# Decoder layer on one core: the third sequence's keys and queries projected in attention's prologue, and a barrier that does not drain GpSimd

### What is the reference?

```python
x = x + mamba2(layernorm(x), ...)                       # 32 x 100 x 256
x = x + xattn(layernorm(x), ctx, ctx, mask, Wq, Wk, Wv, Wo)
x = x + ffn(layernorm(x), Wg, W1, W2)                   # top 2 of 8 experts

def xattn(queries, keys, values, mask, Wq, Wk, Wv, Wo):
    q = einsum('bsd,hdk->bhsk', queries, Wq)
    k = einsum('bsd,hdk->bhsk', keys, Wk)
    v = einsum('bsd,hdk->bhsk', values, Wv)
    attn = einsum('bhsk,bhtk->bhst', q, k) / sqrt(DK)
    attn = where(mask == 0, -inf, attn)
    p = softmax(attn, axis=-1)
    o = einsum('bhst,bhtk->bhsk', p, v)
    return o.transpose(0, 2, 1, 3).reshape(...) @ Wo.T

def ffn(x, Wg, W1, W2):
    topk_scores, topk_idx = top_k(x @ Wg, 2)
    topk_probs = softmax(topk_scores)
    h = silu(einsum('nc,ech->enh', x, W1))
    return einsum('ne,enc->nc', combine, einsum('enh,ehc->enc', h, W2))
```

### What does the change do?

The prologue projects the keys and queries of sequence 2 on TensorE, with their copies on ScalarE and the subtractions that give the low parts on VectorE, ahead of the maxima of sequence 0; the first turn of the loop leaves them out. The products for those first maxima go to the four score banks in turn instead of the two shared banks, and wait only for the maximum four heads earlier. The block of attention ends without the drain of GpSimd.

```diff
--- before.py
+++ after.py
@@ -877,6 +877,10 @@
 
         max_t = psum[0:NH, O, NG * L:NG * L + L]
 
+        def max_bank(n, h):
+
+            return SCORE + h % 4 if n == 0 else KV + (h + 1) % 2
+
         def score_pairs(banks):
 
             return banks.rearrange("p (j q) -> p j q", q=QW)[:, :, 0:2 * L]
@@ -885,7 +889,7 @@
 
             return type(m) is not int or 0 <= 2 * m + p + k < SEQS
 
-        block = ctx.enter_context(nc.Block())
+        block = ctx.enter_context(nc.Block(no_gpsimd_drain=True))
 
         @block.sync
         def _(sp):
@@ -988,8 +992,10 @@
             def project_k(m, p):
                 n = at(m, p)
                 pe.wait_ge(p_clo, n + 1)
-                if n >= 2:
+                if n >= 3:
                     pe.wait_ge(v_max, NH * (n - 1))
+                if n == 2:
+                    pe.wait_ge(v_klo, 2 * KD)
                 if n == 1:
                     pe.wait_ge(act_v, NC)
                 for k in range(KD):
@@ -1021,14 +1027,15 @@
                 for h in heads:
                     if h == 0:
                         pe.wait_ge(kq_in[p], 16 * TURNS * (m + 1))
-                    if h < 2 and n == 0:
-                        pe.wait_ge(v_klo, 2 * KD)
+                    if n == 0:
+                        if h >= 4:
+                            pe.wait_ge(v_max, h - 3)
                     elif h < 2:
                         pe.wait_ge(act_v, NC * n + 2 + h)
                     else:
                         pe.wait_ge(v_max, NH * n + h - 1)
                     r, j = h // 2, h % 2
-                    pe.matmul(psum[0:L, KV + (h + 1) % 2, 0:CP], queries[p][:, r, j * L:(j + 1) * L],
+                    pe.matmul(psum[0:L, max_bank(n, h), 0:CP], queries[p][:, r, j * L:(j + 1) * L],
                               keys[p][:, r, :], start=True, stop=True).then_inc(pe_max, 1)
 
             def max_transpose(m, p):
@@ -1109,6 +1116,9 @@
                 project_k(0, 1)
                 norm_transposes(0, 1)
                 project_q(0, 1)
+                project_k(1, 0)
+                norm_transposes(1, 0)
+                project_q(1, 0)
                 max_scores(0, 0, range(NH))
                 max_transpose(0, 0)
 
@@ -1116,11 +1126,12 @@
                 nxt = after(m, p, 1) if has(m, p, 1) else None
                 prv = after(m, p, -1) if has(m, p, -1) else None
                 aft = after(m, p, 2) if has(m, p, 2) else None
-                if aft:
+                ahead = has(m, p, -1)
+                if aft and ahead:
                     project_k(*aft)
                     norm_transposes(*aft)
                 scores(m, p, 0)
-                if aft:
+                if aft and ahead:
                     project_q(*aft)
                 scores(m, p, 1)
                 if nxt:
@@ -1245,16 +1256,20 @@
                 norm_copy(0, 1)
                 queries_high(0, 1)
                 split_context(1, 0)
+                key_copy(1, 0)
+                norm_copy(1, 0)
+                queries_high(1, 0)
 
             def sequence(m, p):
                 nxt = after(m, p, 1) if has(m, p, 1) else None
                 prv = after(m, p, -1) if has(m, p, -1) else None
                 aft = after(m, p, 2) if has(m, p, 2) else None
-                if aft:
+                ahead = has(m, p, -1)
+                if aft and ahead:
                     key_copy(*aft)
                     norm_copy(*aft)
                 exps(m, p, 0)
-                if aft:
+                if aft and ahead:
                     queries_high(*aft)
                 exps(m, p, 1)
                 if nxt:
@@ -1371,7 +1386,9 @@
                     if h == 0 and has(m, p, -1):
                         dve.wait_ge(pe_maxt, n)
                     dve.wait_ge(pe_max, NH * n + h + 1)
-                    dve.tensor_tensor_reduce(out=scored[h % 2][:], in0=psum[0:L, KV + (h + 1) % 2, 0:CP], in1=bias_row[:],
+                    if n == 0 and h >= 2:
+                        dve.wait_ge(v_max, h - 1)
+                    dve.tensor_tensor_reduce(out=scored[h % 2][:], in0=psum[0:L, max_bank(n, h), 0:CP], in1=bias_row[:],
                                              scale=1.0, scalar=-3e38, op0=ALU.add, op1=ALU.max,
                                              accum_out=row_max[:, h:h + 1]).then_inc(v_max, 1)
 
@@ -1410,6 +1427,8 @@
                 key_low(0, 1)
                 queries_low(0, 1)
                 normalize(1, 0)
+                key_low(1, 0)
+                queries_low(1, 0)
                 maxima(0, 0, range(NH))
                 place_shift(0, 0)
 
```

### Where does the old version spend its time?

The page is one execution under the profiler, slowest core; times in us unless marked ns, Lnnn a source line. Parts: engine busy times, 40 slices in busy tenths (PEclk is TensorE's granted clock), DMA queues, the critical chain, the costliest instruction groups (busy, mean ns, idle before and its releaser), DMA issues. The chain is left out here.

```text
span 1265.8 us, 28065 instructions
## 1 busy us (share of the span) xinstructions
PE 1157.5 (91%) x9931; PEld 944.0 (75%) x9931; DVE 832.3 (66%) x2718; ACT 598.5 (47%) x1234; POOL 407.6 (32%) x352
## 2 busy tenths in 40 slices
PE   4899999999967999999999999999999628999995
PEld 2566667766655888888888888888888426899994
DVE  5788888888645677777677686776777432444442
ACT  2665667656522445545445455455545212444441
POOL 1134344343441022113224233133231521444443
PEclk9899999999976999999999999999999958999998
DMA  4899980000027877886867977877966369444442
GB/s 133 188 198 197 204 174 1 1 1 1 1 69 165 203 168 196 213 195 188 230 154 199 241 183 209 197 185 205 231 173 159 96 236 386 79 81 76 77 74 32
DMA packets 171453, 189.92 MB, mean 150 GB/s; under 512 B 56553, under 2 KB 158902, under 8 KB 171318
## 3 DMA queue, kind: packets, MB, share of 16 engines
q1 hardware_dynamic: 150806, 166.50, 53.1%
q0 software_dynamic: 12304, 14.10, 6.9%
q10 hardware_dynamic: 8208, 7.53, 2.2%
HBM read 123.66 MB, written 91.09 MB: 170 GB/s over the span
## 5 line engine op out<-in xcount | busy, mean ns | idle before, releaser
L1374 DVE CUSTOM_DVE_ANT_0 scored<-psum_c,bias_row 100x362 f32<-100x362 f32 x512 | 263.4, 534 | 89.6 <-PE psum_c L1031 80.0
L1220 ACT ACTIVATE probs<-psum_c 121x800 f32<-121x800 f32 (+1 forms) x192 | 160.9, 838 | 75.2 <-PE psum_c L1056 75.2
L1031 PE MATMUL psum_c<-keys,queries 96*100 96x362 f32 x512 | 177.1, 375 | 8.8 <-DMA queries<-query_turn 7.3
L1052 PE MATMUL psum_c<-queries,keys 96*121 96x256 f32 (+1 forms) x768 | 160.6, 290 | 0.0
L296 PE MATMUL psum_m<-u_t,w_in 128*128 128x400 f32 x320 | 129.0, 538 | 8.6 <-DVE acc L543 8.6
L2040 POOL DMA_INDIRECT out<-y,x x57 | 88.2, 1547 | 144.1 <-DMA out<-y,x 113.0
L1056 PE MATMUL psum_c<-shift,shift_w 116*121 116x400 f32 (+1 forms) x384 | 133.4, 348 | 0.8 <-DVE shift L1383 0.8
L1052 PEld LDWEIGHTS psum_c<-queries,keys 96*121 96x121 f32 (+1 forms) x768 | 129.9, 184 | 1.7
L1031 PEld LDWEIGHTS psum_c<-keys,queries 96*100 96x100 f32 x512 | 83.0, 167 | 47.2 <-DVE row_max L1374 27.2
L1293 POOL TENSOR_TENSOR ctx_lo<-ctx_raw,ctx_hi 128x724 fp32r<-128x724 f32 x32 | 55.9, 1748 | 170.6 <-ACT ctx_hi L1184 170.6
L543 DVE SCALAR_TENSOR_TENSOR acc<-psum_m,conv_w,acc 128x396 f32<-128x396 f32 x144 | 88.6, 625 | 25.8 <-ACT acc L408 22.1
(11 more groups left out here) (222 smaller groups left out, 2636.0 us busy)
## 6 DMA issues: line engine op xcount, KB each, us to landing
keys<-key_turn SPq DMA_DIRECT2D x96, 362.0 KB, 5.6
slot_scratch<-in_empty SPq DMA_DIRECT2D x3, 8643.0 KB, 94.1
w_f<-split_scratch SPq DMA_DIRECT2D x8, 2048.0 KB, 18.0
key_turn<-k_hi SPq DMA_DIRECT2D x32, 362.0 KB, 4.9
key_turn<-k_lo SPq DMA_DIRECT2D x32, 362.0 KB, 6.3
ctx_raw<-in_ctx_t SPq DMA_DIRECT2D x32, 361.0 KB, 6.4
queries<-query_turn SPq DMA_DIRECT2D x192, 50.0 KB, 6.2
ws_raw<-in_w SPq DMA_DIRECT2D x16, 512.0 KB, 6.8
```

The lines of the kernel that those rows point to most:

```text
L1031: pe.matmul(psum[0:L, KV + (h + 1) % 2, 0:CP], queries[p][:, r, j * L:(j + 1) * L], keys[p][:, r, :], start=True, stop=True).then_inc(pe_m ...
L1052: pe.matmul(out[:, QW * j:QW * (j + 1)], keys[p][:, 2 * g + j, cols], queries[p][:, 2 * g + j, :], start=j == 0, stop=False)
L1220: act.activation(probs[pr][0:rows, c, :].rearrange("p (a b) -> p a b", b=2 * L), score_pairs(psum[0:rows, first:first + 2, :].rearrange("p ...
L1374: dve.tensor_tensor_reduce(out=scored[h % 2][:], in0=psum[0:L, KV + (h + 1) % 2, 0:CP], in1=bias_row[:], scale=1.0, scalar=-3e38, op0=ALU. ...
```

### What were the times without the change?

| | before |
|---|---|
| median of three runs | 1264.16 us (1263.1 to 1266.99) |
| the profiled execution's own time | 1267.57 us |
| its span | 1265.8 us |
| TensorE busy with matmuls | 1157.5 us, 91% |
| VectorE busy | 832.3 us, 66% |
| ScalarE busy | 598.5 us, 47% |
| GpSimd busy | 407.6 us, 32% |
| mean granted TensorE clock | 0.958 of full speed |

### What happened to the run time?

New time over old: 0.9958, so close to no change.

The changed kernel took 1259.3 us (median of 20 runs, 1256.3 to 1263.39) against 1265.32 us (20 runs, 1260.34 to 1268.68) for the kernel before: a ratio of 0.9958, 95% interval 0.9948 to 0.9968, or 5.3 us less. The profiled execution took 1263.01 us, its span was 1261.2 us, and the mean granted TensorE clock 0.961. Busy times hardly moved, with TensorE at 1158.1 us.

A forecast was written before the change was run, and what follows sets the result against it. The prediction took TensorE's waits to bound two stretches, the barrier after attention and attention's prologue. Its sum was 1264.2 - 4.3 - 2.0 = 1257.9 us; it predicted 1258.0 us, between 1254.5 and 1261.5.

The forecast's parts named there:

- the barrier behind attention: End of attention's block: without the wait for the last scatters to land, it opens near 1010.1 us, some 4.3 us gained.
- the new prologue: Prologue of attention: maxima end 2 us late, but 3.9 us of key projection go and 1 us is saved; about 2 gained.
- That the gain at the barrier reaches the end: After both stretches: TensorE is nearly always busy between them, so what either saves should reach the end undiminished.
- The landing of the key store: Prologue: key copies wait for the second sequence's key store, issued at 379.72 us, 6.3 us to land, so until 386.0.
- the key projection between the first maxima and the scores: Prologue: the 3.9 us from this projection at 394.97 us up to the scores are gone.
- Four score banks for the maxima: Prologue: maxima start near 389 us, run back to back near 0.5 us each, some 8 us instead of 10.5.
- The prediction's own case for a slower kernel: Stores land some 4 us later, prologue loses 2 us, barrier awaits another transfer and gains nothing: 1266 us; slower 0.04.

### Why the total was right and both of its parts were wrong

The kernel became 5.3 us faster (0.9958, interval 0.9948 to 0.9968) because the barrier behind attention gave 8.5 us and the new prologue took 2.0 us back. With the barrier alone changed the kernel took 0.9933 of its time (0.9918 to 0.9949), with the prologue alone changed 1.0016 (1.0003 to 1.0028). The prediction had 4.3 and 2.0 us gained; its sum of 6.3 came near by luck, because one error covered most of the other.

**The barrier: right in direction, half the size, and not for the landing alone.** The change takes the drain, an instruction that held GpSimd's sequencer, out of the block's end. The prediction took the start of the last scatter in the timeline for its issue, held that the block's end waits for the scatters to land, and let the barrier open half a microsecond after GpSimd had executed the last one. Adding an instruction that makes GpSimd execute its scatters before a barrier without the drain shows that state: the engine then idles 3.76 us around the barrier where it had idled 8.26. So 4.5 us were held behind the execution, near the 4.3 forecast, but the landing is the smaller part of them: in the trace of before the last scatter left the engine at 1009.5 us and had landed at 1011.2, and the drain ended only at 1014.1, 2.9 us later, with no transfer under way. With the prologue alone changed, and the drain in place, it was 2.9 us again. What the drain does in that time no run here shows; the near hit of this term is luck.

With neither the drain nor that instruction GpSimd idles only the 0.30 us between two scatters: in the changed kernel the other engines passed the barrier at 1011.4 us of the span, while two scatters of attention were executed only at 1012.61 and 1013.90. GpSimd's arrival at the barrier does not say that the work issued to it is done, so the other engines' routing of the last tokens ran beside those scatters, worth 3.5 us more. What ends the wait now is the last store of the residual, for which SyncE waited 0.9 us at the barrier. The trace of before had the early arrival: GpSimd's sequencer, the part that takes instructions from the program, stood in the drain from 1003.5 us, with four scatters still to be executed, and SyncE, the last of the other engines, arrived at 1005.3. In the changed kernel TensorE went on 0.36 us after SyncE's arrival; the same behind 1005.3, in place of 1014.44, makes 8.8 us, an estimate from these rows, and 8.5 us were measured. The Trainium skill, in GPSIMD Engine Reference, section 2.1 Instruction dispatch, describes GpSimd's sequencer as pushing instructions onto a queue that the cores read; the scatters executed behind the open barrier agree with that.

**That the gain at the barrier reaches the end: right.** From the last sequence's maxima to the end the profiled executions take 272 to 274 us without the drain and 279 to 281 with it. The prologue's loss went through attention as well: 2.2 us at the second sequence's maxima, 2.0 us at the last's.

**The landing of the key store: mis-sized.** The prediction saw that the third sequence's key copies must wait until the second's store has emptied the buffer that both use, but put that store by the kernel's median, 6.3 us from issue to landing. In the prologue it is issued behind nine loads of keys and queries and one of context on the same queue, and it landed 7.9 us after its issue in the changed kernel and 8.2 to 9.0 us after it in three more executions with this prologue. The trace of before had this store too: SyncE's next load of keys waits for this store and is issued at 388.31, 8.6 us after the store's issue at 379.72. With buffers of their own for the third sequence, and so no wait for the store, the maxima started 3.6 us earlier and attention ended 3.9 us earlier in the trace than in the changed kernel, 1.8 us earlier than before the change (all counted from a copy early in attention that the change does not reach): without that wait the new prologue gains in attention about what was forecast, with it it loses.

**TensorE's clock: missing from the prediction.** It priced the query projection at full clock and took the key projection between the first maxima and the scores as 3.9 us that would simply go. In both kernels TensorE idles in the prologue (before, 7.33 us ahead of the first maxima; in the changed kernel 2.9 us ahead of the third key projection and 4.07 us behind it), and from these idle stretches to the end of the maxima the granted clock is 0.50, the 1.2 GHz level. So the third sequence's query projection took 2.03 us, where the second's, at full clock, took 1.14. Behind the maxima, before, the key projection took up most of the time at half clock: the clock was back at 1.00, 2.4 GHz, 4.2 us after they had ended. With that projection gone from there, the scores and the value projection ran at half clock in its place, until 7.5 us after the maxima. The stretch from the first score that waits for the shift to the first product for the second sequence's maxima took 7.0 us against 4.9, although it holds less work; the prediction's terms make it 3.9. These 3.1 us are the largest part of what the prologue missed; the key copies came 1.2 us later than forecast, and the query projection took 0.8 us more. That the clock comes back later because the key projection is gone is not shown: in three more executions with the new prologue it was back 4.3 to 6.0 us after the maxima, and the stretch took 5.6 to 6.3 us.

With products that nothing reads in the idle stretches the clock stayed at 1.00, the stretch took 4.1 us, and attention ended 2.5 us earlier in the trace than in the changed kernel. The Trainium skill, in TensorE: Matmul & The Clock Gate, Part 1, says that the throttled state is the default and activity releases it; these rows agree.

**Four score banks for the maxima: right.** The sixteen maxima ran 0.46 us apart and took 7.3 us in place of 9.8. It was spent on the later start: they began 6.0 us later and ended 3.6 us later than before, against 4 and 2 forecast (the forecast's own terms add up to 4.9 us for the start).

The prediction's own case for a slower kernel had the prologue losing 2 us, as it did, through a store that lands 4 us later than priced; the store landed 1.6 to 2.7 us later, and the lower clock added to it. The same case let the barrier gain nothing because of another transfer; there is one, the residual's store, and it cost 0.9 us.

How much of the 2.0 us belongs to the store and how much to the clock is not a clean split: without the wait for the store TensorE idles less (0.45 us in place of 4.07), and the clock came back sooner too. The two traces, of one execution each, show that either remedy removes at least the loss within attention. Their totals do not show it: with the clock held the ratio to before was 0.9951 (0.9931 to 0.997), without the wait 0.9948 (0.9925 to 0.997), and the changed kernel's 0.9958 lies in both intervals.

### What carries over to other kernels?

At a barrier, look for when an engine's sequencer arrives, and not only for when the engine executes its last instruction; here they were 6 us apart. Look up when a transfer landed before an idle time behind it is put down to its landing. Take the landing time of a transfer that a new step will wait for from the row that waits for it now, and not from a median over the kernel. When work moves out of a stretch, price what goes and what follows at the clock that the trace shows there: work that went at half clock may leave its place at half clock to what follows. And when one change has two parts, time them apart, since a good sum can be the difference of two misses.

### What did the runs show of the hardware that was not expected?

- With the drain GpSimd's sequencer stood 10.63 us at the barrier, from before its last four scatters were executed until 2.9 us after the last had landed. A barrier without the drain opened while GpSimd still had two scatters to execute in the changed kernel, and three with the barrier alone changed (from 1008.14 to 1010.72 us, against 1007.93); 3.5 us were gained by that beside the 4.5 us that the drain held behind the execution.
- TensorE's clock came back to 1.00 between 4.3 and 7.5 us after the first maxima in four executions with the new prologue, though the same products ran behind them; the cause is left open.
- The same mark early in attention, behind a first stage that no change reaches, stood at 374.41 to 379.63 us of the span in seven profiled executions. That is 5.2 us of variation from the first stage, as much as the change is worth; its cause is left open. Differences of 2 us had to be read from a mark behind it.
